# Quantised stage of a decoder kernel: W's row maxima from |W| times a row of smoothing factors, with splits and residual selection moved out of the stage

## Chip, cores and metric

One Trainium2 chip, all 8 cores (two dies of four). A batch row of the input goes to a pair of cores, and each core of a pair delivers one half of its 512 tokens. The metric is device time in microseconds of the slowest core, the median of three runs.

## What is computed

Three blocks in a row, each behind a residual connection: a two-layer retention decoder with feed-forward blocks, then a quantised expert (the place of the change), then a dense-plus-routed MLP. The quantised expert is called once with the expert's weight W (512 outputs by 512 inputs, the first 256 outputs "gate", the last 256 "up") and once with a second weight (512 by 256, "ctx"):

```
def _smooth_quant_linear(x, w):            # x: [T, D], w: [O, D]
    amax_x = max|x| over T                 # per column
    amax_w = max|w| over O
    s  = maximum(sqrt(maximum(amax_x, EPS) / maximum(amax_w, EPS)), EPS)
    xs = x / s ;  ws = w * s
    x_scale = maximum(max|xs| per row, EPS) / 127
    w_scale = maximum(max|ws| per row, EPS) / 127
    x_q = clip(round(xs / x_scale), -127, 127)
    w_q = clip(round(ws / w_scale), -127, 127)
    return x_q @ w_q.T * x_scale * w_scale.T

def _expert_forward(xe, guw, dw):
    gate, up = split(_smooth_quant_linear(xe, guw), 2)
    return _smooth_quant_linear(silu(gate) * up, dw)
```

## The kernel before

Every core holds 512 tokens of a batch row as four tiles of 128 rows (t = 0 to 3) in `resid`, and features as four groups of 128 (k = 0 to 3). Each matrix product of the decoder and the MLP is made of three products of fp32r halves (a rounded high part and the remainder), lines 195 to 197. So each loaded weight chunk has to be split first: ACT rounds one half of a chunk (L804), DVE subtracts (L1029), and POOL does the other half itself, a multiplication by one (`round_high`, L1517) and a subtraction (L1540). `split_in(17)` is the split of the MLP's second chunk, `WEIGHT_CHUNKS + 1`.

The order of the work is written out by hand: each of the four engines PE, DVE, ACT and POOL has its own in-order list, and semaphores join them. The lists are the `quant_first` and `quant_second` functions of each engine; in the order of the data, `quant_first` is:

- Both halves of the normalised rows are transposed on PE (L610); DVE takes the column maxima (L1314), and with W's column maxima from earlier it makes the ratio (L1321, L1323), POOL its root (L1596), DVE the factor `S_` (L1330) and its reciprocal `RS` (L1332).
- X side: ACT scales k = 0 and 1 out of PSUM (L947), DVE k = 2 and 3 (L1348). PE turns the scaled X back to rows (L627), DVE takes the row maxima of the four tiles (L1351) and makes `x_scale` and its reciprocal (L1337, L1339).
- W side: POOL multiplies the turned W by `S_` (L1614), PE turns it back (L634), DVE takes four row maxima (L1355), and again L1337, L1339.
- Rounding: ACT adds a large constant to X times the reciprocal, out of PSUM (L955, four tiles), then the same for W (L959). The constant is subtracted, with output in bf16, by POOL for tiles 0 and 1 (L1618 for X, L1621 for W) and by DVE for tiles 2 and 3 (L1359 for X, L1365 for W). PE transposes the integers (L644 for X, L657 for W), DVE clips them out of PSUM (L1362, L1368).
- The product is 16 matmuls (L666). DVE multiplies each 512-wide output tile by `x_scale` and by the row `q_row` of the `w_scale`s (L1377), which PE spreads from a column (L617) and ACT copies (L962). ACT takes the SiLU of the gate half (L965), DVE multiplies by the up half (L1381).

`keep_running` (L595) is a number of dummy matmuls of 512 columns. Between these steps there are pieces that the expert does not need: ACT and DVE select the core's own half of the residual (L952, then L1371 between W's clip and the first dequantisation), and POOL makes its half of `split_in(17)` after W's integers (L1517, L1540), ahead of the second root. `quant_second` repeats the pattern with a width of 256; its ratio, root and factor are L1321 to L1332 again, and it multiplies L975 and L1395 by them. `mlp_turn`, `mlp_head` and `route` follow.

## Time and profile before

| | |
|---|---|
| median of 3 runs | 534.59 us (534.18 to 534.74) |
| the profiled execution, its own time | 534.28 us |
| its span, slowest core (core 3) | 532.4 us (other cores 530.6 to 532.0) |
| busy share of the span: PE / DVE / ACT / POOL | 92% / 69% / 39% / 45% |
| the quantised stage, from the end of the decoder's last product to the MLP's first | 400.4 to 448.0 us |
| granted TensorE clock, mean of the core | 0.993 |

The span runs from the first to the last instruction of a core; the execution's own time is 1.9 us more. PE is the bound of the kernel as a whole, but its busy share falls in slices 31 to 34 of 40, which are the quantised stage; there the end is set by a chain through all four engines. Times below are microseconds from the start of the span on core 3.

### The profile page before, as it was taken

The page shows a single profiled execution, that of the slowest core. Times are in us where ns is not written, and L with a number is a line of the kernel's source. Part 1 is how long each engine was busy: PE and PEld are TensorE (multiplying, and loading weights), DVE is VectorE, ACT ScalarE, POOL GpSimd, SP SyncE. Part 2 cuts the span into 40 slices and gives each one's busy share as a digit, 9 for nine tenths or more (in the row PEclk, how much of TensorE's full clock was granted, in tenths as well). Part 3 has the DMA queues.
Part 4 walks back from the last instruction along what each step waited for, and adds up shares of the span by engine and source line. Part 5 has one row for each costly group of instructions (what it writes and reads, how often), then busy time and mean ns, then how long its engine had stood idle before and what let it go on. Part 6 is the DMA issues. An engine that isn't in the chain of part 4 may idle for free.

```text
span 532.4 us, 8721 instructions; the slowest of 8 cores (530.6 to 532.4 us)
## 1 busy us (share of the span) xinstructions
PE 490.5 (92%) x3480; PEld 439.8 (83%) x3480; DVE 366.0 (69%) x566; ACT 205.2 (39%) x391; POOL 242.3 (45%) x181
## 2 busy tenths in 40 slices
PE   0589999999999999999999999999997788999997
PEld 0588999888899988989998889999975445999996
DVE  4777766669656266667666696496566985699883
ACT  1254544463433133444445634153221641342320
POOL 2632662683363264226726733632514601565751
PEclk9999999999999999999999999999999899899999
DMA  7602200524223020013006382212020010045421
GB/s 221 201 2 97 103 1 9 228 81 156 82 79 100 21 79 1 1 71 125 4 4 235 117 298 100 80 70 89 12 96 14 19 61 2 7 164 187 195 82 41
DMA packets 10344, 47.07 MB, mean 88 GB/s; under 512 B 1728, under 2 KB 2112, under 8 KB 5952
## 3 DMA queue, kind: packets, MB, share of 16 engines
q1 hardware_dynamic: 10016, 46.42, 24.6%
q8 instruction: 28, 0.46, 0.4%
q10 hardware_dynamic: 288, 0.09, 0.1%
q14 instruction: 12, 0.10, 0.1%
HBM read 45.99 MB, written 0.52 MB: 87 GB/s over the span
## 4 chain that ended last, share of the span: by engine, by line
PE 70%; DVE 10%; POOL 8%; issue 7%; ACT 4%; DMA 1%; SPq 0%; POOLq 0%; ACTq 0%; DVEq 0%
PE bank L195 21%; PE bank L197 20%; PE bank L196 20%; PE bank L433 2%; PE bank L390 2%; POOL w_in L1540 1%; POOL ffn_hidden L1517 1%; POOL w_in L1517 1%; DMA resid<-x_rows_dram 1%; DVE x_rows L1068 1%; POOL rstd L1526 1%; DVE stats L1055 1%; DVE w_in L1029 1%; PE bank L417 1%; POOL w_in L1531 1%
## 5 line engine op out<-in xcount | busy, mean ns | idle before, releaser
L195 PE MATMUL bank<-x_turned,w_in 128*128 128x256 f32 x528 | 151.8, 287 | 0.4 <-issue 0.4
L196 PE MATMUL bank<-x_turned,w_in 128*128 128x256 f32 x528 | 150.0, 284 | 0.0
L197 PE MATMUL bank<-x_turned,w_in 128*128 128x256 f32 x528 | 149.9, 284 | 0.0
L195 PEld LDWEIGHTS bank<-x_turned,w_in 128*128 128x128 f32 x528 | 101.8, 193 | 2.5 <-ACT x_turned L1004 0.9
L196 PEld LDWEIGHTS bank<-x_turned,w_in 128*128 128x128 f32 x528 | 101.8, 193 | 0.9
L1517 POOL TENSOR_TENSOR ffn_hidden<-hidden,one 128x512 fp32r<-128x512 f32 x41 | 49.8, 1217 | 115.1 <-ACT hidden L924 77.3
L197 PEld LDWEIGHTS bank<-x_turned,w_in 128*128 128x128 f32 x528 | 101.8, 193 | 0.0
L1029 DVE TENSOR_TENSOR ffn_hidden<-hidden,ffn_hidden 128x512 fp32r<-128x512 f32 x41 | 53.8, 1321 | 47.7 <-POOL ffn_hidden L1517 47.7
L1540 POOL TENSOR_TENSOR w_in<-raw_in,w_in 128x1024 fp32r<-128x1024 f32 x25 | 64.6, 2582 | 2.0
L195 PE MATMUL bank<-w_out,ffn_hidden 128*128 128x512 f32 x164 | 64.7, 394 | 0.0
L196 PE MATMUL bank<-w_out,ffn_hidden 128*128 128x512 f32 x164 | 64.1, 391 | 0.0
L197 PE MATMUL bank<-w_out,ffn_hidden 128*128 128x512 f32 x164 | 63.9, 390 | 0.0
L924 ACT ACTIVATE hidden<-bank,params 128x256 f32<-128x256 f32 x64 | 30.2, 473 | 73.1 <-PE bank L197 73.1
L1517 POOL TENSOR_TENSOR w_in<-raw_in,one 128x1024 fp32r<-128x1024 f32 x25 | 47.5, 1900 | 3.2 <-DVE x_turned L1029 3.2
L1029 DVE TENSOR_TENSOR w_in<-raw_in,w_in 128x1024 fp32r<-128x1024 f32 x23 | 46.0, 1999 | 1.0 <-ACT w_in L804 0.8
L195 PE MATMUL bank<-w_in,x_turned 128*128 128x256 f32 x128 | 38.4, 300 | 4.3 <-DVE x_turned L1029 4.1
L1029 DVE TENSOR_TENSOR w_out<-raw_out,w_out 128x1024 fp32r<-128x1024 f32 (+2 forms) x27 | 37.6, 1391 | 4.5 <-ACT w_out L810 4.4
L810 ACT ACTIVATE w_out<-raw_out 128x1024 fp32r<-128x1024 f32 (+2 forms) x25 | 30.0, 1200 | 27.1 <-PE bank L197 27.1
L196 PE MATMUL bank<-w_in,x_turned 128*128 128x256 f32 x128 | 36.9, 288 | 0.0
L197 PE MATMUL bank<-w_in,x_turned 128*128 128x256 f32 x128 | 36.8, 288 | 0.0
L1526 POOL TENSOR_TENSOR rstd<-var_eps,minus_half 128x2 f32<-128x2 f32 (+1 forms) x17 | 11.6, 685 | 55.0 <-DVE var_eps L1063 54.8
L197 PEld LDWEIGHTS bank<-w_out,ffn_hidden 128*128 128x128 f32 x164 | 30.8, 188 | 6.7
(201 smaller groups left out, 928.1 us busy)
## 6 DMA issues: line engine op xcount, KB each, us to landing
raw_in<-wa_mlp_dram SPq DMA_DIRECT2D x9, 1024.0 KB, 6.7
raw_in<-wa_attn_dram SPq DMA_DIRECT2D x8, 1024.0 KB, 5.8
raw_in<-wa_ffn_dram SPq DMA_DIRECT2D x8, 1024.0 KB, 8.5
raw_out<-wb_ffn_dram SPq DMA_DIRECT2D x8, 1024.0 KB, 5.8
raw_out<-wb_mlp_dram SPq DMA_DIRECT2D x9, 512.0 KB, 4.6
raw_out<-wb_attn_dram SPq DMA_DIRECT2D x8, 256.0 KB, 3.5
quant_area_attn<-quant_w_dram SPq DMA_DIRECT2D x1, 1024.0 KB, 6.7
quant_area_attn<-x_rows_dram SPq DMA_DIRECT2D x1, 1024.0 KB, 11.7
```

The lines of the kernel that those rows point to most:

```text
L195: pe.matmul(out_, wh, vh, start=start, stop=False)
L196: pe.matmul(out_, wh, vl, start=False, stop=False)
L197: return pe.matmul(out_, wl, vh, start=False, stop=stop)
L390: mm = pe.matmul(bank[2 + r][:, j * HALF:HALF + j * P], kT[rows, n % 2, kp, keys], qT[rows, n % 2, qp, rest], start=(kp, qp) == (0, 0), st ...
L417: mm = pe.matmul(o[:, rest], vH[:, n % 2, t, r, :, :].rearrange("p s n -> p (s n)"), S_diag[:, r, 0, cols], start=t == 0 and h == 0, stop= ...
L433: mm = pe.matmul(bank[5][:, at_:at_ + HEAD], yT[:, r, t * P:(t + 1) * P], centre[:, :], start=True, stop=True)
L810: act.activation(WB[:, g % 2, 0, 0:n], rawB[:, g % 2, 0:n], ACT.Copy).then_inc(s["wb_hi"], 1)
L924: act.activation(hid[:, ft, :], bank[ft][:, 0:HALF], ACT.Gelu_apprx_tanh, bias=b1[:, l * CHUNKS + c, ft:ft + 1]).then_inc(s["f_gelu"], 1)
L1029: return dve.tensor_tensor(dst, full, f(hi), ALU.subtract)
L1517: return pool.tensor_tensor(hi, full, one[:, 0:1].to_broadcast([P, n]), ALU.mult)
L1526: pool.tensor_tensor(rstd[:, cols], ve[:, cols], mhalf[:, cols], ALU.pow).then_inc(s["norm_pow"], 1)
L1540: pool.tensor_tensor(WA[:, g % 2, 1, 0:WSPLIT], rawA[:, g % 2, 0:WSPLIT], f(WA[:, g % 2, 0, 0:WSPLIT]), ALU.subtract).then_inc(s["wa_lo_po ...
```

## The change

- **W's row maxima.** PE spreads the four columns of `S_` to a row of 512 in bank 2 (new L626). Before that, in the last layer's items 5 and 6, ACT has put |W| in the place of W's rows (L953, two instructions of 128x1024). DVE multiplies |W| by the row and takes the maximum in one call (L1374, four of 128x512, which the build makes into two instructions each), and does so ahead of X's row maxima.
- **W before X** in all that follows: ACT rounds W tiles 0 to 2, then X's four; DVE rounds W's tile 3 itself out of PSUM (L1382); POOL and DVE make W's integers first (L1644, L1386), then X's (L1647, L1392). PE turns W back with 12 transposes, and with 4 more once the fused operations have released bank 2.
- **Narrower dequantisation.** Only the gate half is multiplied by `q_row` (L1401, 256 wide). The up half stays in PSUM and is multiplied by `x_scale` and the SiLU's result (L1405). The `w_scale` of the up columns goes into the second call's smoothing instead: one small multiplication ahead of the ratio and one after the reciprocal.
- **Splits and residual selection.** POOL's `split_in(17)` goes ahead of the stage. ACT's first half of the selection goes ahead of it too, its second half (L962) is a multiplication on ACT in the stage, and the sum is on POOL (L1651) after X's integers.

The core of the diff:

```diff
@@ PE
-                for t in range(TT):
+                for t in part:
                     mm = pe.matmul(o[:, t * P:(t + 1) * P], qs[:, WS, t:t + 1].to_broadcast([P, P]), ident[:, :], start=True, stop=True)
...
                 keep_running(bank[2], 12)
+                pe.wait_ge(s["qs_s"], 1)
+                for k in range(KT):
+                    mm = pe.matmul(bank[2][:, k * P:(k + 1) * P], qs[:, S_, k:k + 1].to_broadcast([P, P]), ident[:, :], start=True, stop=True)
+                mm.then_inc(s["qs_row"], 1)
...
+                pe.wait_ge(s["qw_rowmax"], TT)
+                for k in range(KT):
+                    mm = pe.transpose(bank[W_BACK_BANKS[-1]][:, k * P:(k + 1) * P], wT[:, k, (TT - 1) * P:TT * P], ident[:, :])
+                mm.then_inc(s["qw_back"], 1)
...
+                scale_row(bank[5], range(QI // P))
+
+                pe.wait_ge(s["qx_round"], 3)
+                keep_running(bank[7], 3)
@@ ACT
+                if last and i in (5, 6):
+                    half = qw_rows[1][:, HT * (i - 5):HT * (i - 4), :]
+                    act.wait_ge(s["qw_turned"], 4)
+                    act.activation(half, half, ACT.Abs).then_inc(s["qw_abs"], 1)
...
-                act.activation(X2[:, :, :], X[:, 0:HT, :], ACT.Copy, scale=own[:, 0:1]).then_inc(s["x2_first"], 1)
+                act.wait_ge(s["qx_back"], TT)
+                act.activation(q_sT[:, HT:TT, :], X[:, HT:TT, :], ACT.Copy, scale=own[:, 1:2]).then_inc(s["x2_second"], 1)
@@ DVE
+                if st == 2:
+                    dve.tensor_tensor(qs[:, AX_, 0:K], qs[:, AX_, 0:K], qs[:, WS, K:2 * K], ALU.mult).then_inc(s["qs_up"], 1)
+                    dve.wait_ge(s["qs_up"], 1)
...
+                for t in range(TT):
+                    dve.tensor_tensor_reduce(out=qw_rows[1][:, t, :], in0=qw_rows[1][:, t, :], in1=bank[2][:, :], scale=1.0, scalar=0.0,
+                                             op0=ALU.mult, op1=ALU.max, accum_out=qs[:, WM, t:t + 1]).then_inc(s["qw_rowmax"], 1)
+                row_scales(1, "qw", TT, WM, WS, WR)
...
-                for t in range(TT):
-                    dve.wait_ge(s["qw_back"], t + 1)
-                    dve.tensor_reduce(qs[:, WM, t:t + 1], bank[QUANT_BANKS[t]][:, :], AX.X, ALU.max, apply_absolute_value=True).then_inc(s["qw_rowmax"], 1)
...
-                dve.scalar_tensor_tensor(out=X2[:, :, :], in0=X[:, HT:TT, :], scalar=own[:, 1:2], in1=X2[:, :, :],
-                                         op0=ALU.mult, op1=ALU.add).then_inc(s["x2_picked"], 1)
...
-                        dve.scalar_tensor_tensor(out=q_h[:, t, :], in0=bank[2 + t][:, :], scalar=qs[:, XS, t:t + 1], in1=q_row,
-                                                 op0=ALU.mult, op1=ALU.mult).then_inc(s["q_deq"], 1)
+                        dve.scalar_tensor_tensor(out=q_h[:, t, 0:QI], in0=bank[2 + t][:, 0:QI], scalar=qs[:, XS, t:t + 1],
+                                                 in1=q_row[:, 0:QI], op0=ALU.mult, op1=ALU.mult).then_inc(s["q_deq"], 1)
@@ POOL
+            split_in(WEIGHT_CHUNKS + 1)
             for t in range(HT):
                 norm_pow("qn", 1 + t, (t,))
...
-            split_in(WEIGHT_CHUNKS + 1)
+            pool.wait_ge(s["x2_first"], 1)
+            pool.wait_ge(s["x2_second"], 1)
+            pool.wait_ge(s["qx_int"], 2)
+            pool.tensor_tensor(X2[:, :, :], X2[:, :, :], q_sT[:, HT:TT, :], ALU.add).then_inc(s["x2_picked"], 1)
```

How the order moves, at three places. DVE from the scaling of X (the first row) to the product; `bank` is PSUM, `quant_area_attn` W's rows and X's rounded rows, `quant_area_h` the integers. Before:

```order
L1348 TENSOR_SCALAR quant_area_xt<-bank,quant_scales 128x512 x2
L1351 TENSOR_REDUCE quant_scales<-bank 128x1 x4
L1337 TENSOR_SCALAR quant_scales<-quant_scales 128x4
L1339 RECIPROCAL quant_scales<-quant_scales 128x4
L1355 TENSOR_REDUCE quant_scales<-bank 128x1 x4
L1337 TENSOR_SCALAR quant_scales<-quant_scales 128x4
L1339 RECIPROCAL quant_scales<-quant_scales 128x4
L1359 TENSOR_SCALAR quant_area_h<-quant_area_attn 128x512 x2
L1362 TENSOR_SCALAR quant_area_h<-bank 128x1024 x2
L1365 TENSOR_SCALAR quant_area_h<-quant_area_attn 128x512 x2
L1368 TENSOR_SCALAR quant_area_h<-bank 128x1024 x2
L1371 SCALAR_TENSOR_TENSOR x_affine<-resid,own_half,x_affine 128x1024
```

And now, from the last of the four fused operations on:

```order
L1374 ISA quant_area_attn,quant_scales<-quant_area_attn,bank 128x512
L1374 ISA quant_scales 128x1
L1359 TENSOR_SCALAR quant_scales<-quant_scales 128x4
L1361 RECIPROCAL quant_scales<-quant_scales 128x4
L1379 TENSOR_REDUCE quant_scales<-bank 128x1 x4
L1359 TENSOR_SCALAR quant_scales<-quant_scales 128x4
L1361 RECIPROCAL quant_scales<-quant_scales 128x4
L1382 TENSOR_SCALAR quant_area_attn<-bank,quant_scales 128x512
L1386 TENSOR_SCALAR quant_area_h<-quant_area_attn 128x512 x2
L1389 TENSOR_SCALAR quant_area_h<-bank 128x1024 x2
L1392 TENSOR_SCALAR quant_area_h<-quant_area_attn 128x512 x2
L1395 TENSOR_SCALAR quant_area_h<-bank 128x1024 x2
```

The fused operations stand ahead of X's maxima, one more rounding stands ahead of the first integers, and the selection L1371 is gone. On POOL, from the decoder's last `round_high` to the second root, before:

```order
L1517 TENSOR_TENSOR ffn_hidden<-hidden,one 128x512 x2
L1526 TENSOR_TENSOR rstd<-var_eps,minus_half 128x1 x2
L1596 TENSOR_TENSOR quant_scales<-quant_scales,plus_half 128x4
L1614 TENSOR_TENSOR quant_w_turned<-quant_w_turned,quant_scales 128x512 x4
L1618 TENSOR_TENSOR quant_area_h<-quant_area_attn,magic 128x512 x2
L1621 TENSOR_TENSOR quant_area_h<-quant_area_attn,magic 128x512 x2
L1517 TENSOR_TENSOR w_in<-raw_in,one 128x1024
L1540 TENSOR_TENSOR w_in<-raw_in,w_in 128x1024
L1596 TENSOR_TENSOR quant_scales<-quant_scales,plus_half 128x2
```

and now:

```order
L1542 TENSOR_TENSOR ffn_hidden<-hidden,one 128x512 x2
L1542 TENSOR_TENSOR w_in<-raw_in,one 128x1024
L1565 TENSOR_TENSOR w_in<-raw_in,w_in 128x1024
L1551 TENSOR_TENSOR rstd<-var_eps,minus_half 128x1 x2
L1621 TENSOR_TENSOR quant_scales<-quant_scales,plus_half 128x4
L1640 TENSOR_TENSOR quant_w_turned<-quant_w_turned,quant_scales 128x512 x4
L1644 TENSOR_TENSOR quant_area_h<-quant_area_attn,magic 128x512 x2
L1647 TENSOR_TENSOR quant_area_h<-quant_area_attn,magic 128x512 x2
L1651 TENSOR_TENSOR x_affine<-x_affine,quant_area_xt 128x1024
L1621 TENSOR_TENSOR quant_scales<-quant_scales,plus_half 128x2
```

The split has moved ahead of the three roots and the multiplications, and the sum of the selection stands where the split was. PE between the dummy matmuls and the product, before:

```order
L595 MATMUL bank<-ident_bf 128x512 x12
L627 MATMUL bank<-ident,quant_area_xt 128x128 x16
L634 MATMUL bank<-ident,quant_w_turned 128x128 x16
L595 MATMUL bank<-ident_bf 128x512 x3
L644 MATMUL bank<-ident_bf,quant_area_h 128x128 x16
L617 MATMUL bank<-ident,quant_scales 128x128 x4
L595 MATMUL bank<-ident_bf 128x512 x3
L657 MATMUL bank<-ident_bf,quant_area_h 128x128 x16
L595 MATMUL bank<-ident_bf 128x512 x5
L666 MATMUL bank<-quant_area_h 128x512 x16
```

and now:

```order
L595 MATMUL bank<-ident_bf 128x512 x12
L626 MATMUL bank<-ident,quant_scales 128x128 x4
L631 MATMUL bank<-ident,quant_area_xt 128x128 x16
L638 MATMUL bank<-ident,quant_w_turned 128x128 x12
L643 MATMUL bank<-ident,quant_w_turned 128x128 x4
L651 MATMUL bank<-ident_bf,quant_area_h 128x128 x16
L617 MATMUL bank<-ident,quant_scales 128x128 x2
L595 MATMUL bank<-ident_bf 128x512 x3
L663 MATMUL bank<-ident_bf,quant_area_h 128x128 x16
L595 MATMUL bank<-ident_bf 128x512 x5
L673 MATMUL bank<-quant_area_h 128x512 x16
```

Three dummy matmuls fewer stand between the transposes of the scaled W and those of the first integers, and the integers of W (L651) come ahead of those of X (L663).

## Rows read from the trace of the kernel before

**Rows 1.** The page, its first line.

```profile
span 532.4 us, 8721 instructions; the slowest of 8 cores (530.6 to 532.4 us)
```

**Rows 2.** Chain that ended last: start us, us, engine, what it writes, line.

```profile
409.86 2.50 DVE quant_scales L1351 x4
412.76 2.38 DVE quant_scales L1355 x4
...
423.37 7.02 issue
```

**Rows 3.** Timeline, DVE: start us, us, operation, output<-inputs, count [idle before <-releaser].

```profile
407.44 1.41 DVE L1348 TENSOR_SCALAR quant_area_xt<-bank,quant_scales 128x512 f32<-128x512 f32 x2
415.17 0.54 DVE L1337 TENSOR_SCALAR quant_scales<-quant_scales 128x4 f32<-128x4 f32 x1
415.84 0.73 DVE L1359 TENSOR_SCALAR quant_area_h<-quant_area_attn 128x512 bf16<-128x512 f32 x2
418.36 2.81 DVE L1365 TENSOR_SCALAR quant_area_h<-quant_area_attn 128x512 bf16<-128x512 f32 x2
421.54 1.29 DVE L1368 TENSOR_SCALAR quant_area_h<-bank 128x1024 bf16<-128x1024 bf16 x2 [0.38 <-PE bank L657]
422.75 1.70 DVE L1371 SCALAR_TENSOR_TENSOR x_affine<-resid,own_half,x_affine 128x1024 f32<-128x1024 f32 x1
427.02 0.74 DVE L1377 SCALAR_TENSOR_TENSOR quant_area_xt<-bank,quant_scales,hidden 128x512 f32<-128x512 f32 x1
428.24 0.43 DVE L1381 TENSOR_TENSOR quant_area_attn<-quant_area_attn,quant_area_xt 128x256 f32<-128x256 f32 x1 [0.15 <-ACT quant_area_attn L965]
430.00 0.16 DVE L1321 TENSOR_TENSOR quant_scales<-quant_scales 128x2 f32<-128x2 f32 x1
```

**Rows 4.** Timeline, POOL.

```profile
399.57 0.56 POOL L1526 TENSOR_TENSOR rstd<-var_eps,minus_half 128x1 f32<-128x1 f32 x1 [10.45 <-DVE var_eps L1063]
407.28 4.03 POOL L1614 TENSOR_TENSOR quant_w_turned<-quant_w_turned,quant_scales 128x512 f32<-128x512 f32 x4 [0.28 <-DVE quant_scales L1330]
413.65 2.04 POOL L1618 TENSOR_TENSOR quant_area_h<-quant_area_attn,magic 128x512 bf16<-128x512 f32 x2 [2.34 <-ACT quant_area_attn L955]
416.81 2.04 POOL L1621 TENSOR_TENSOR quant_area_h<-quant_area_attn,magic 128x512 bf16<-128x512 f32 x2 [1.13 <-ACT quant_area_attn L959]
418.81 2.07 POOL L1517 TENSOR_TENSOR w_in<-raw_in,one 128x1024 fp32r<-128x1024 f32 x1
420.96 2.41 POOL L1540 TENSOR_TENSOR w_in<-raw_in,w_in 128x1024 fp32r<-128x1024 f32 x1
```

**Rows 5.** Timeline, PE.

```profile
409.99 2.03 PE L634 MATMUL bank<-ident,quant_w_turned 128*128 128x128 f32 x16
414.30 0.82 PE L595 MATMUL bank<-ident_bf 128*128 128x512 bf16 x3 [2.28 <-ACT quant_area_attn L955]
417.12 1.92 PE L617 MATMUL bank<-ident,quant_scales 128*128 128x128 f32 x8
422.98 3.61 PE L666 MATMUL bank<-quant_area_h 128*128 128x512 bf16 x16 [0.28 <-DVE quant_area_h L1368]
```

**Rows 6.** Timeline, ACT.

```profile
412.80 2.78 ACT L955 ACTIVATE quant_area_attn<-bank,magic,quant_scales 128x512 f32<-128x512 f32 x4 [3.05 <-DVE quant_scales L1339]
415.96 2.78 ACT L959 ACTIVATE quant_area_attn<-bank,magic,quant_scales 128x512 f32<-128x512 f32 x4 [0.38 <-DVE quant_scales L1339]
```

**Rows 7.** One line's instructions, L1365: duration ns min/median/max, first and last start us.

```profile
L1365 DVE TENSOR_SCALAR quant_area_h<-quant_area_attn x2: 777/1444/2111, 418.4 to 419.1; 128x512 bf16<-128x512 f32 x2
```

**Rows 8.** Stretches: length, busy us of PE, PEld, DVE, ACT, POOL (x count), PE clock, DMA.

```profile
415.20:418.60 3.40, 3.00 (x22) 2.66 (x20) 2.79 (x7) 3.02 (x5) 2.27 (x3) 0.53 0.00 0
418.60:422.00 3.40, 2.54 (x25) 1.75 (x25) 3.02 (x3) 2.02 (x3) 3.32 (x3) 0.97 0.00 0
...
453.80:456.10 2.30, 2.30 (x23) 2.30 (x23) 0.88 (x2) 1.98 (x2) 1.27 (x2) 1.00 0.00 0
456.10:459.50 3.40, 3.40 (x19) 3.40 (x19) 3.33 (x5) 0.03 (x1) 3.32 (x2) 0.54 0.00 0
```

More of the change, by code:

```diff
@@ L948, in quant_first @@
                                    scale=qs[:, RS, k:k + 1]).then_inc(s["qx_scaled"], 1)
-                act.wait_ge(s["masks_loaded"], 16 * MASKS)
-                act.wait_ge(s["ln_low"], KT // 2 * 4 * LAYERS)
-                act.activation(X2[:, :, :], X[:, 0:HT, :], ACT.Copy, scale=own[:, 0:1]).then_inc(s["x2_first"], 1)
+                act.wait_ge(s["qx_back"], TT)
+                act.activation(q_sT[:, HT:TT, :], X[:, HT:TT, :], ACT.Copy, scale=own[:, 1:2]).then_inc(s["x2_second"], 1)
+                act.wait_ge(s["qw_recip"], 1)
+                for t in range(TT - 1):
+                    act.wait_ge(s["qw_back"], t + 1)
+                    act.activation(qw_rows[1][:, t, :], bank[W_BACK_BANKS[t]][:, :], ACT.Identity, scale=qs[:, WR, t:t + 1],
+                                   bias=magic[:, 0:1]).then_inc(s["qw_round"], 1)
                 act.wait_ge(s["qx_recip"], 1)
@@ L956, in quant_first @@
                                    bias=magic[:, 0:1]).then_inc(s["qx_round"], 1)
-                act.wait_ge(s["qw_recip"], 1)
-                for t in range(TT):
-                    act.activation(qw_rows[1][:, t, :], bank[QUANT_BANKS[t]][:, :], ACT.Identity, scale=qs[:, WR, t:t + 1],
-                                   bias=magic[:, 0:1]).then_inc(s["qw_round"], 1)
                 act.wait_ge(s["qr_row"], 1)
-                act.activation(q_row, bank[6][:, :], ACT.Copy).then_inc(s["qr_copied"], 1)
+                act.activation(q_row[:, 0:QI], bank[5][:, 0:QI], ACT.Copy).then_inc(s["qr_copied"], 1)
                 for t in range(TT):
@@ L998, in _ @@
             act.activation(R[:, 0, :, :], Rraw[:, :, :], ACT.Copy).then_inc(s["r_hi"], 1)
+            act.wait_ge(s["ln_low"], KT // 2 * 4 * LAYERS)
+            act.wait_ge(s["qn_rows"], 1)
+            act.activation(X2[:, :, :], X[:, 0:HT, :], ACT.Copy, scale=own[:, 0:1]).then_inc(s["x2_first"], 1)
             quant_first()
```

77 lines of the change are left out of this document (41 added, 36 removed).

## Prediction

> **What bounds the kernel now.** I read the page first: the span of 532.4 us [rows 1] is almost everywhere full PE work that this change does not touch. Only the quantised stage, 400.4 to 448.0, has a chain through all engines, so I read the chain of waits there. It runs through DVE's two sets of row maxima, 2.50 us for X at 409.86 and 2.38 for W at 412.76 [rows 2]. After that it is misleading: it follows POOL's list to the second root and names 7.02 us of "issue" [rows 2], in which POOL only waits for data. So from 415 on I went by the timelines of DVE, POOL, PE and ACT. Four things are to be seen there:
>
> - DVE's small scale operation (128x4) at 415.17 takes 0.54 us where such operations take 0.16 [rows 3]. It ends at 415.71, just when POOL's pair from 413.65 ends (415.69) [rows 4].
> - DVE's two subtractions from W at 418.36 take 2.81 us, the same two from X at 415.84 take 0.73 [rows 3]; the longer single one is 2.11 us [rows 7]. POOL is busy throughout, up to `split_in(17)` at 418.81 and 420.96 [rows 4].
> - So the clips start only at 421.54, 0.37 after the last subtraction ends at 421.17, and the product at 422.98 [rows 3, 5], 1.81 after it.
> - DVE then spends 1.70 us on the residual selection, 422.75 to 424.45 [rows 3].
>
> **The sum, up to the product.** I rebuild the stage from 408.85, where DVE's last X scaling ends (407.44 + 1.41) [rows 3]. Everything before that stays.
>
> 1. *Fused multiply-and-maximum, four.* No such instruction is in the trace. The main one reads one input from PSUM, one from SBUF, and has a small second one behind it. Lower bound: the pitch of the plain maxima, 2.38 / 4 = 0.60 [rows 2]. Upper bound: half rate or held up by POOL. Doubling the 0.60 and adding a small operation of 0.16 makes 1.36; the held-up subtraction of 2.11 [rows 7] is the far end. I take 0.75, the nearest row with two inputs (0.74) [rows 3]: its overlap with its neighbour should pay for most of the second instruction. 4 x 0.75 = 3.0, so W's maxima end at 411.85. The row of factors costs PE four matmuls of the kind that took 1.92 us at a low clock [rows 5], half of that at full clock, between 407.2 and 408.2. DVE is not ready for it before 408.85: nothing on the path.
> 2. *W's rounding on ACT* starts 0.44 after the maxima end, as X's did (412.36 to 412.80) [rows 2, 6]: 412.3. W has been turned back by then: before, 16 transposes ended at 412.02 [rows 5], now 12, gated by POOL's last multiplication at 411.31 [rows 4].
> 3. *POOL's W integers* start 0.85 after ACT's first (412.80 to 413.65) [rows 4, 6]: 413.15 to 415.2.
> 4. *X's maxima* (2.50) run from 412.2 to 414.7. Their small scale operation then meets POOL's pair as it did before and ends with it, 415.2. ACT's X rounding begins 0.27 after (415.69 to 415.96) [rows 4, 6]: 415.5, and POOL's X integers may start at 416.3.
> 5. *W's integers on DVE.* DVE rounds W's tile 3 (about 0.7), 415.35 to 416.05, subtracts tile 2 (0.4) to 416.4, and POOL, waiting since 416.3, goes first: 1.02 for one tile, to 417.4. DVE's tile 3 ends at 417.7. This is the same alternation as at 418.36.
> 6. W's clips 418.1 to 419.4 (0.37, 1.29 [rows 3]); X's two subtractions free of POOL, 0.73, to 420.03; product 1.81 later at **421.84**, against 422.98: **-1.14**.
>
> Here lies the choice: with `split_in(17)` still behind the integers, step 6 would have met it. The Trainium skill, page SBUF — State Buffer, section "Who interferes with whom", calls the pair of ports that DVE and GpSimd share an exclusive lock, which a DVE instruction with at most one SBUF input outside the two-port modes does not take; by it the fused operations run free of POOL's multiplications and step 1 stays near its lower end. The trace agrees for the other side of the rule: 0.54 and 2.81 us where 0.16 and 0.73 are normal.
>
> **After the product.** Before, the last wide dequantisation began at 427.02, although PE ended at 426.59 (422.98 + 3.61) [rows 3, 5]: DVE was late by 0.43, from the selection and from four operations of 0.74. The selection is gone from DVE, the dequantisation is half as wide (0.43, the row of 256 [rows 3]), and the multiplication by the up half stays at 0.43. Saved: 0.43 and 0.74 - 0.43 = 0.31, together **-0.74**. In `quant_second` two small operations are added, one ahead of the root and one ahead of ACT's scaling, each 0.16 [rows 3] and 0.04 to the next: **+0.40**.
>
> **At no cost.** `split_in(17)` (2.07 + 2.41) goes where POOL idles 10.45 us before 399.57 [rows 4]; it may hold up DVE's last split of the hidden layer by 1.9 us, which PE needs only 4 us later. The two |W| on ACT stand between GELUs with gaps of a microsecond or more. POOL's sum of the selection (2.41 at most) starts at 420.0 and ends 7 us before the second root. If any of these covers failed, its price would be its own length.
>
> Sum: -1.14 - 0.74 + 0.40 = **-1.48 us**. The profiled execution took 534.28, so 532.8; it stands 0.31 below the median of 534.59. For the median I forecast **533.1**.
>
> **The rivals.**
>
> *A. TensorE stays at its lower level (22%, 534.9).* After the idle 2.28 us from 412.02 [rows 5] the granted clock fell: 0.53 of full over 415.2 to 418.6, that is 1.2 GHz for nearly all of it, with PE busy 3.00 of 3.40 us, and 0.97 afterwards [rows 8]. The changed list idles there too and has less to do behind it, in pieces of four transposes a microsecond apart. If the clock then comes back only near 422, PE is the late one: from 417.7 a transposition group (0.4), the two scale matmuls (0.96), three dummies at 0.45 (3.61 / 16, doubled) and 16 X transposes (1.7, below the 2.03 of fp32 ones [rows 5]) end at 422.1, the clips and the product follow at 423.6. That is 1.8 later than my sum. For it: the sparse list. Against: X's transposes and dummies fill PE from 418 on.
>
> *B. The router's fall of the clock is avoided (14%, 531.5).* Behind narrow router matmuls (453.8 to 456.1) the clock averages 0.54 over 456.1 to 459.5 [rows 8], a loss of 3.4 x 0.46 = 1.6 us. A stage that ends 1 to 2 us earlier shifts this work; whether the fall follows it the trace cannot say. If it is missed, 533.1 - 1.6.
>
> *C. The fused operation is the new bound (10%, 535.3, slower).* In the place of W's maxima, at 408.85, every later step hangs on it. At 1.3 us each (half rate, or alternating with POOL's multiplications, which are busy to 411.31 [rows 4]) it adds 4 x 0.55 = 2.2. It decides from 0.75 + 1.48 / 4 = 1.12 us on. For: it was never measured here and is two instructions. Against: it has one input in PSUM, and DVE's other such operations run at 0.74 beside anything. The Trainium skill, page Vector Engine (DVE) Microarchitecture Reference, section "Points that are easy to get wrong", says that the scalar-tensor-tensor shape with two non-bf16 SBUF sources runs at half throughput, as no port is left for the accumulator; taken over to this operation it gives this rival, taken literally it does not apply, since the factors lie in PSUM. No run here shows it yet.
>
> *D. The low clock lasts through the product (5%, 538.5):* A, and 16 products at twice 3.61 us.
>
> *E. The early split does not vanish (3%, about 534.6):* POOL's split delays the decoder's last products by over a microsecond, so that stage loses what the other gains.
>
> **How the numbers follow.** My forecast has 46%, A 22%, B 14%, C 10%, D 5%, E 3%. About 0.2%, 1.07 us, is what a measurement of this kernel can tell from no change: faster is below 533.52, slower above 535.66. The forecast's own range is 532.4 to 533.9 (POOL or DVE first in step 5 is worth 0.6, the fused operation 0.6 to 0.9 is worth 0.6 either way); three quarters of it, 36%, are faster. With B and a little of A that is 0.53. Slower: D, a part of C and of A, 0.12. The rest, 0.35, lies between. 531.3 to 535.5 leaves out D, half of B's lower side and the tails of C.
>
> **What would show it.** Right: the fused operations at 0.7 to 0.8 apart from 408.85, the small X scale ending with POOL's W integers, DVE's last two subtractions at 0.73 together, the product at about 421.8, the last multiplication by up 5.0 after it instead of 5.7, the MLP's first matmul at 446.5 instead of 448.0. Wrong: fused operations over 1.1 us (C); a clock below full after 418.6 and PE as the releaser of the clips (A, D); a clock at 1.00 behind the router (B); later decoder products before 400 (E).

## The result and the profile after

The median of 20 runs is 533.35 us, against 534.54 for 20 runs of the kernel before on the same chips; the ratio is 0.9976, with a 95% interval of 0.9967 to 0.9984. So the change makes the kernel 0.24% faster, between 0.16 and 0.33%: just beyond what the prediction took as measurable. 533.1 was forecast. The profiled execution took 532.78 us, the number that the prediction's sum gave for it (532.8). That agreement is luck in part: several of its terms were wrong, and errors of both signs cancelled.

The page of the kernel after begins with:

```profile
span 531.0 us, 8735 instructions; the slowest of 8 cores (527.7 to 531.0 us)
```

Before, the eight cores lay within 1.8 us [rows 1]; now they lie 3.3 apart. Core 3 was the slowest before and stands at 529.9 now; the slowest now is core 7. I read core 3 first, against its own rows of before. DVE's timeline on core 3 after the change (columns as in rows 3); the last X scaling ends at 409.25, where it ended at 408.85 before:

```profile
409.16 0.68 DVE L1374 CUSTOM_DVE_ANT_0 quant_area_attn<-quant_area_attn,bank 128x512 f32<-128x512 f32 x1
409.76 0.08 DVE L1374 DVE_READ_ACCUMULATOR2_ANT quant_scales<- 128x1 f32 x1
409.76 0.68 DVE L1374 CUSTOM_DVE_ANT_0 quant_area_attn<-quant_area_attn,bank 128x512 f32<-128x512 f32 x1
...
412.01 2.45 DVE L1379 TENSOR_REDUCE quant_scales<-bank 128x1 f32<-128x512 f32 x4
414.50 0.61 DVE L1359 TENSOR_SCALAR quant_scales<-quant_scales 128x4 f32<-128x4 f32 x1
...
415.87 0.75 DVE L1386 TENSOR_SCALAR quant_area_h<-quant_area_attn 128x512 bf16<-128x512 f32 x2
417.00 1.29 DVE L1389 TENSOR_SCALAR quant_area_h<-bank 128x1024 bf16<-128x1024 bf16 x2 [0.38 <-PE bank L651]
418.21 0.93 DVE L1392 TENSOR_SCALAR quant_area_h<-quant_area_attn 128x512 bf16<-128x512 f32 x2
420.62 1.29 DVE L1395 TENSOR_SCALAR quant_area_h<-bank 128x1024 bf16<-128x1024 bf16 x2 [1.48 <-PE bank L663]
...
426.03 1.06 DVE L1405 SCALAR_TENSOR_TENSOR quant_area_attn<-bank,quant_scales,quant_area_attn 128x256 f32<-128x256 f32 x2
...
428.23 0.69 DVE L1412 TENSOR_REDUCE quant_scales<-bank 128x2 f32<-128x512 f32 x1 [0.55 <-PE bank L684]
```

POOL's timeline on the same core:

```profile
413.04 2.04 POOL L1644 TENSOR_TENSOR quant_area_h<-quant_area_attn,magic 128x512 bf16<-128x512 f32 x2 [1.34 <-ACT quant_area_attn L966]
416.21 2.31 POOL L1647 TENSOR_TENSOR quant_area_h<-quant_area_attn,magic 128x512 bf16<-128x512 f32 x2 [1.13 <-ACT quant_area_attn L970]
```

And PE's:

```profile
414.22 0.38 PE L651 MATMUL bank<-ident_bf,quant_area_h 128*128 128x128 bf16 x4 [1.49 <-POOL quant_area_h L1644]
415.13 0.40 PE L651 MATMUL bank<-ident_bf,quant_area_h 128*128 128x128 bf16 x4 [0.53 <-POOL quant_area_h L1644]
416.34 0.73 PE L651 MATMUL bank<-ident_bf,quant_area_h 128*128 128x128 bf16 x8 [0.81 <-DVE quant_area_h L1386]
416.91 0.90 PE L617 MATMUL bank<-ident,quant_scales 128*128 128x128 f32 x4
417.60 1.49 PE L595 MATMUL bank<-ident_bf 128*128 128x512 bf16 x3
418.88 1.89 PE L663 MATMUL bank<-ident_bf,quant_area_h 128*128 128x128 bf16 x16
...
421.96 3.63 PE L673 MATMUL bank<-quant_area_h 128*128 128x512 bf16 x16
...
427.38 0.59 PE L595 MATMUL bank<-ident_bf 128*128 128x512 bf16 x2
427.81 0.38 PE L684 MATMUL bank<-ident,quant_area_attn 128*128 128x128 f32 x2
```

Four things are to be seen. The fused operations lie 0.61 apart. The last two subtractions (L1392) take 0.93 instead of 2.81 [rows 3]. But the clips behind them (L1395) now wait 1.48 us, and for PE: its list from 416.34 on runs slowly. And behind the product DVE's last column maximum waits 0.55, also for PE (L684). The stretches of core 3 (columns as in rows 8):

```profile
413.70:417.10 3.40, 1.54 (x18) 1.12 (x19) 2.95 (x8) 2.35 (x4) 2.27 (x3) 1.00 0.00 0
417.20:420.60 3.40, 3.40 (x24) 2.57 (x23) 1.94 (x4) 2.49 (x4) 2.61 (x3) 0.50 0.02 5
450.00:465.00 15.00, 15.00 (x119) 14.51 (x118) 9.57 (x10) 6.46 (x8) 8.13 (x5) 1.00 0.11 37
```

PE ran the first of them at the full 2.4 GHz, with work for 1.54 of 3.40 us, and the second, in which it was never idle, at 1.2. From 450 to 465, where the clock averaged 0.54 for a while before [rows 8], it stays at 1.00. Core 7 differs from core 3 in both places:

```profile
414.30:421.00 6.70, 5.97 (x34) 4.34 (x35) 4.14 (x9) 4.20 (x6) 4.65 (x3) 0.50 0.01 2
455.30:458.50 3.20, 3.20 (x17) 3.20 (x17) 3.13 (x5) 0.00 (x0) 3.12 (x2) 0.50 0.00 0
```

To compare cores and kernels I cut each core's span at four instructions: the end of DVE's last X scaling, the first matmul of the product, the end of the second column maximum, and the MLP's first matmul. For before and after, from the timelines of the profiled executions, in us:

| | to the X scaling | to the product | to the 2nd maximum | to the MLP | to the end | span |
|---|---|---|---|---|---|---|
| before, core 3 | 408.85 | 14.13 | 6.99 | 18.06 | 84.4 | 532.4 |
| after, core 3 | 409.25 | 12.71 | 6.96 | 18.12 | 82.9 | 529.9 |
| after, core 6 | 408.98 | 11.61 | 6.96 | 18.11 | 84.3 | 530.0 |
| after, core 7 | 407.93 | 13.58 | 6.94 | 18.12 | 84.4 | 531.0 |

Before, all cores had 14.13 to 14.36 in the second column and 84.35 to 84.53 in the last. After, the second column lies between 11.61 (core 6, no low clock in the stage) and 13.58 (core 7, a low stretch twice as long as on core 3), and the last is 82.9 on six cores, 84.3 and 84.4 on cores 6 and 7. The first column moves by -0.1 to +1.0 from core to core; the shift is there within the first 45 us already, holds to about 0.1 us up to the stage, and appears in every kernel below, so I take it for a chance of each execution. On core 6 a low clock belongs to it (0.66 of full over 27 to 32 us, where core 3 has 1.00).

The metric takes the slowest of eight such draws. Runs in which one die was several per cent slower at a lower clock are left out of the comparisons. Over the others (26 of before, taken beside the first experiments, and 18 of after), the core in the middle fell from 531.46 to 529.16 us in the mean, 2.3 us; the slowest fell only from 532.72 to 531.24, 1.5 us.

### The profile page after: what moved, and what is told of

It reads as the page before. It is cut to its first block, busy times and chain, and to the rows that moved or that the text cites. A ratio compares the mean times of both kernels' runs of the same rounds, so it can differ in the third digit from the quotient of the medians.

```text
span 531.0 us, 8735 instructions; the slowest of 8 cores (527.7 to 531.0 us)
## 1 busy us (share of the span) xinstructions
PE 491.7 (93%) x3481; PEld 440.7 (83%) x3481; DVE 365.4 (69%) x572; ACT 207.9 (39%) x393; POOL 245.5 (46%) x182
## 4 chain that ended last, share of the span: by engine, by line
PE 70%; DVE 11%; issue 7%; POOL 7%; ACT 3%; DMA 1%; POOLq 0%; ACTq 0%; DVEq 0%
PE bank L195 21%; PE bank L197 20%; PE bank L196 20%; PE bank L433 2%; PE bank L390 2%; POOL ffn_hidden L1542 1%; DVE stats L1069 1%; DVE x_rows L1082 1%; POOL w_in L1565 1%; POOL rstd L1551 1%; DVE w_in L1043 1%; PE bank L417 1%; POOL w_in L1556 1%; POOL y_rstd L1546 1%; DMA resid<-x_rows_dram 1%
## 5 line engine op out<-in xcount | busy, mean ns | idle before, releaser
L1043 DVE TENSOR_TENSOR ffn_hidden<-hidden,ffn_hidden 128x512 fp32r<-128x512 f32 x41 | 55.5, 1362 | 47.7 <-POOL ffn_hidden L1542 47.7
L197 PEld LDWEIGHTS bank<-w_out,ffn_hidden 128*128 128x128 f32 x164 | 30.8, 188 | 6.7
L195 PEld LDWEIGHTS bank<-w_out,ffn_hidden 128*128 128x128 f32 x164 | 30.9, 188 | 6.1 <-issue 0.4
```

Of the source, the lines that this page charges most:

```text
L195: pe.matmul(out_, wh, vh, start=start, stop=False)
L197: return pe.matmul(out_, wl, vh, start=False, stop=stop)
L1043: return dve.tensor_tensor(dst, full, f(hi), ALU.subtract)
```

## The experiments

The four columns above are used throughout; "before" or "after" names the kernel that an edit starts from. All kernels compute the whole reference.

**The split alone.** The kernel before, with `split_in` of the MLP's first chunk moved ahead, and nothing else.

```diff
                     ffn_item(l, i)
+            split_in(WEIGHT_CHUNKS + 1)
             for t in range(HT):
...
-            split_in(WEIGHT_CHUNKS + 1)
             quant_root(2, QI // P)
```

> The kernel before, with only POOL's split_in(17) moved ahead of the stage. Theory 1 (POOL's split held DVE up): DVE's two subtractions from W fall from 2.81 us to about 1.1 (only the first one still meets POOL's integer pair), the selection from 1.70 to about 1.2, the product starts 1.3 to 1.7 us earlier after the last X scaling than the 14.13 us of before (422.98 - 408.85); the time falls by 1.3 to 1.7 us, ratio 0.997. Theory 2 (PE at its lower clock would have been late anyway): the subtractions get shorter but the product starts less than 1 us earlier, ratio 0.998 to 1.000. If the router's fall of the clock also goes, another 1.6 us.

It took 533.67 us against 534.44, ratio 0.9986 (0.9977 to 0.9995). On five cores the low stretch lasted beyond the X transposes, over the scale matmuls (L617) behind them, and the product came after 13.28 to 13.66 us. On core 5, where it ended as the scale matmuls began, and on cores 3 and 7, which had none in the stage, it came after 12.43 or 12.50. So both theories held, each on its cores. DVE's timeline on core 1:

```profile
417.71 1.11 DVE L1365 TENSOR_SCALAR quant_area_h<-quant_area_attn 128x512 bf16<-128x512 f32 x2
420.17 1.29 DVE L1368 TENSOR_SCALAR quant_area_h<-bank 128x1024 bf16<-128x1024 bf16 x2 [1.34 <-PE bank L657]
421.37 1.27 DVE L1371 SCALAR_TENSOR_TENSOR x_affine<-resid,own_half,x_affine 128x1024 f32<-128x1024 f32 x1
```

The two subtractions fell from 2.81 to 1.11 and the selection from 1.70 to 1.27 [rows 3], so it was POOL's split that had drawn them out. What was gained was partly taken back at once by PE, 1.34 us in front of the clips: with DVE early, the low clock that had cost nothing becomes the bound. All cores still end 84.4 us after the MLP's first matmul.

**PE's gaps filled.** The kernel after, with more dummy matmuls on PE in its gaps between 411 and 415, behind waits for ACT's roundings. They change no data.

```diff
+                pe.wait_ge(s["qw_round"], 1)
+                keep_running(bank[1], 5)
                 pe.wait_ge(s["qw_round"], 2)
                 for t in range(TT):
+                    if t in (1, 2):
+                        pe.wait_ge(s["qw_round"], 3)
+                        keep_running(bank[5], 1 + t)
```

> The changed kernel, with 10 dummy matmuls in PE's three gaps between the transposes of the scaled W and those of W's integers (5 ahead of the first, 2 and 3 ahead of the next two tiles). Theory 1 (the low clock made PE late for X's integers): granted clock 1.00 over the whole quantised stage on all cores, PE's 2 scale matmuls, 3 dummies and 16 X transposes take 0.5 + 0.65 + 0.9 us instead of 0.9 + 1.3 + 1.7, DVE waits under 0.5 us for its X clips instead of 1.48 to 1.99, and the product starts 1.1 us (cores with one low stretch) to 1.7 us (the core with two) earlier; spread between cores smaller; time 1.2 to 2 us below the changed kernel. Theory 2 (DVE and POOL bound it): product within 0.3 us of the changed kernel's 12.7 us after the last X scaling (421.96 - 409.25).

It took 532.47 us (532.05 to 533.31) against 534.44, ratio 0.997 (0.9958 to 0.9982). The product came after 11.60 to 11.84 us on all eight cores. Stretches of core 1:

```profile
410.00:424.00 14.00, 13.06 (x85) 6.90 (x86) 11.49 (x27) 8.31 (x14) 6.84 (x6) 1.00 0.00 1
450.00:453.00 3.00, 3.00 (x29) 3.00 (x29) 1.45 (x2) 2.00 (x2) 1.84 (x2) 1.00 0.00 0
453.20:456.40 3.20, 3.20 (x17) 3.20 (x16) 3.13 (x5) 0.00 (x0) 3.12 (x2) 0.50 0.00 0
```

DVE's timeline on core 1, and then PE's:

```profile
415.44 1.29 DVE L1394 TENSOR_SCALAR quant_area_h<-bank 128x1024 bf16<-128x1024 bf16 x2 [0.38 <-PE bank L656]
416.65 0.93 DVE L1397 TENSOR_SCALAR quant_area_h<-quant_area_attn 128x512 bf16<-128x512 f32 x2
417.95 1.29 DVE L1400 TENSOR_SCALAR quant_area_h<-bank 128x1024 bf16<-128x1024 bf16 x2 [0.38 <-PE bank L668]
```

```profile
416.62 1.41 PE L668 MATMUL bank<-ident_bf,quant_area_h 128*128 128x128 bf16 x16
...
419.30 3.63 PE L678 MATMUL bank<-quant_area_h 128*128 128x512 bf16 x16 [0.19 <-DVE quant_area_h L1400]
```

With the clock at 1.00 through the stage the wait for PE before the last clips is 0.38, the ordinary one, not 1.48, and the X transposes take 1.41, not 1.89. That is the low clock's price in the changed kernel: 12.45 to 13.58 against 11.61, or 0.8 to 2.0 us by core. The time of the slowest core hardly shows it: the ratio is 0.9970 against 0.9976 for the kernel after, well within the two intervals, where 1.2 to 2 us had been expected. Behind the router the cores divide three ways: 82.9 or 83.0 us to the end (cores 4, 6, 7), 84.4 (1, 2, 3, 5) and 86.0 (core 0, low for twice as long), so more cores lost time there than in the profiled execution of the kernel after.

**Plain maxima.** The kernel after, with W turned back in full and four plain reductions as before; the row of factors is left out, and |W|, which ACT still writes, is not used.

```diff
-                for t in range(TT):
-                    dve.tensor_tensor_reduce(out=qw_rows[1][:, t, :], in0=qw_rows[1][:, t, :], in1=bank[2][:, :], scale=1.0, scalar=0.0,
-                                             op0=ALU.mult, op1=ALU.max, accum_out=qs[:, WM, t:t + 1]).then_inc(s["qw_rowmax"], 1)
+                for t in range(TT):
+                    dve.wait_ge(s["qw_back"], t + 1)
+                    dve.tensor_reduce(qs[:, WM, t:t + 1], bank[W_BACK_BANKS[t]][:, :], AX.X, ALU.max, apply_absolute_value=True).then_inc(s["qw_rowmax"], 1)
```

> The changed kernel with W's maxima taken by four plain reductions of the turned-back W (as in the kernel before), still ahead of X's; no row of factors, |W| is computed but not used. Theory 1 (the fused operation is worth what it need not wait for: POOL's four multiplications and PE's transposes): DVE idles from 409.2 to about 412, W's maxima end 2.4 to 2.8 us later, and so does everything down to the product; time 2 to 2.7 us above the changed kernel, ratio to before 1.000 to 1.003. Theory 2 (the low clock of PE covers it): the product moves by less than 1.5 us.

It took 536.63 us, ratio 1.0042 (1.0026 to 1.0059), slower than the kernel before. All cores had a low stretch of twice the usual length in the stage, and the product came after 15.25 to 16.30. To have the fused operation's worth without the clock, I put the same edit on the kernel with filled gaps:

> e2 with W's maxima by four plain reductions of the turned-back W instead of the fused operation. Theory 1 (the fused operation's worth is the wait for POOL's four multiplications, 2.8 us): reductions from 2.9 to 5.3 us after the last X scaling, product at 14.4 to 14.6 on cores that stay at full clock, against 11.61. So of the 4.5 us that the plain form lost in e3 (16.1 against 11.6) about 2.9 are the wait and 1.6 the low clock. Theory 2 (something else hides it): under 13.5.

That took 535.79, ratio 1.0027 (1.0017 to 1.0037). On its cores without a low stretch in the stage (1, 4, 6) the product came after 14.49 to 14.73, against 11.61 to 11.84 with the fused operation: 2.9 us. On the other five the clock fell in the stage although the same dummies stood there. DVE's timeline on core 6 shows it whole:

```profile
407.07 1.41 DVE L1367 TENSOR_SCALAR quant_area_xt<-bank,quant_scales 128x512 f32<-128x512 f32 x2
411.37 2.49 DVE L1370 TENSOR_REDUCE quant_scales<-bank 128x1 f32<-128x512 f32 x4 [2.88 <-PE bank L634]
```

The reductions themselves are as fast as the fused ones (2.49 for four). What the fused operation saves is the wait of 2.88 for W to be scaled and turned back, and only because W's maxima now stand first; the kernel before hid most of that wait under X's maxima [rows 2].

**The dummies behind the product.** The kernel after, and then the kernel before, each without the two dummies ahead of each pair of transposes that follows the product.

```diff
                 for t in range(TT):
-                    keep_running(bank[7], 2)
                     pe.wait_ge(s["q_act"], t + 1)
```

> The changed kernel without the 2 dummy matmuls ahead of each of the four pairs of transposes behind the product (8 in all). Theory 1 (PE's own list bounds this part, which is why the narrower dequantisation gave nothing): DVE's second column maximum comes 0.5 to 0.7 us earlier after the product's start, 6.3 to 6.5 us instead of 6.96, and the time falls by as much if the clock stays at 1.00 behind it. Theory 2 (DVE or ACT bound it): nothing moves. A risk for both: with less work PE may fall to its lower level between here and the second product, which would cost 0.5 to 1 us.

> The kernel before, without the 8 dummies behind the product. Theory 1 (there DVE's wide dequantisation was the bound as well, PE's dummies only just beside it): from the product to the second maximum 6.99 falls by at most 0.3 us, since the last multiplication by up ended 5.69 after the product and transposes and maximum need 1.0 behind it. Theory 2 (PE's dummies were the bound before too, and DVE had slack): 6.3 to 6.4 us as in the changed kernel without them, and then the narrower dequantisation is worth nothing at all.

On the kernel after the third column fell from 6.94-6.96 to 6.33-6.34, and on the two cores that had 6.73 to 6.11 or 6.12: 0.61 on every core. The time was 533.08 us, ratio 0.9974 (0.9965 to 0.9984); no difference from the kernel after (0.9976) can be told from it. In the profiled execution core 1 had a long low stretch behind the router, 85.9 us to the end, which set the time. PE's timeline on core 3 now shows transposes that wait for data, where those of the kernel after stood behind dummies:

```profile
422.69 0.70 PE L683 MATMUL bank<-ident,quant_area_attn 128*128 128x128 f32 x4
423.83 1.01 PE L683 MATMUL bank<-ident,quant_area_attn 128*128 128x128 f32 x4 [0.43 <-DVE quant_area_attn L1404]
```

On the kernel before the same edit gave 0.08 (6.99 to 6.91) and no difference in time, ratio 0.9999 (0.9989 to 1.0009). So the bound changed hands there: DVE before, PE's own list after. Without the dummies on either side the change is worth 6.91 - 6.34 = 0.57 us in this column. This run also has a core whose clock stayed at 1.00 through the stage. Its core 1, and below it core 3 of the kernel before:

```profile
410.00:424.00 14.00, 9.18 (x68) 5.24 (x67) 13.10 (x21) 7.45 (x11) 8.56 (x7) 1.00 0.06 12
```

```profile
410.00:424.00 14.00, 10.18 (x74) 7.17 (x73) 12.91 (x21) 7.45 (x10) 9.82 (x8) 0.88 0.00 0
```

Both reached the product in 14.13 us. Before the change the low clock cost the stage nothing.

**The router spread.** The 24 narrow matmuls of the router (8 columns each) no longer stand in a row: each of its 8 triples follows one of the first 8 triples of the next MLP chunk. On the kernel after and on the kernel before:

```diff
                             mm = split_product(pe, o, hl(w, r, k, slice(ft * P, (ft + 1) * P)), hl(XT2, k), k == 0, k == KT - 1)
+                            if j == 1 and r == 0:
+                                t_, k_ = parts.pop(0)
+                                rr = split_product(pe, bank[4][:, t_ * EXPERTS:(t_ + 1) * EXPERTS], hl(XT2, k_, slice(t_ * P, (t_ + 1) * P)),
+                                                   hl(R, k_), k_ == 0, k_ == KT - 1)
+                                if not parts:
+                                    rr.then_inc(s["r_logits"], 1)
...
-                if j == 0:
-                    route()
-                else:
+                if j:
                     mlp_out(j - 1)
```

> The changed kernel, with the router's 24 narrow matmuls (8 columns each) not in one block but as 8 triples, one behind each of the first 8 triples of the MLP's second head. Theory 1 (the block of narrow matmuls brings the low clock behind it, by chance of its place in time, and that alone makes 82.9 or 84.4 or 85.9 us from the MLP's first matmul to the end of a core): no low stretch between 450 and 465 us on any core, 82.9 us on all 8, the rest as in the changed kernel; time 531.3 to 532.2, and a smaller spread of the runs. Theory 2 (the fall has another cause): low stretches there on one to three cores as before, 84.4 on them. Risk: the logits come 3 us later, so that DVE splits the next chunk later and PE waits for it: over 83 us on all cores.

> The kernel before, with the same spread of the router's matmuls. Theory 1: the low stretch near 457 us is gone on all 8 cores, 82.9 instead of 84.4 us from the MLP's first matmul to the end, 14.1 us to the product unchanged; time 1.5 us below before, ratio 0.997: as much as the whole change brought. Theory 2: ratio 1.000.

From the kernel after: 531.64 us against 534.38, ratio 0.9946 (0.9933 to 0.9958). From the kernel before: 533.13, ratio 0.9976 (0.9966 to 0.9985), as much as the whole change under study. In both, all eight cores take 82.8 to 83.1 us from the MLP's first matmul to the end, and no core has a low stretch behind the router. Core 1 of the first:

```profile
417.60:420.80 3.20, 3.20 (x21) 2.29 (x21) 1.82 (x5) 2.19 (x3) 2.41 (x3) 0.50 0.02 5
450.00:465.00 15.00, 15.00 (x119) 14.51 (x118) 8.34 (x10) 6.48 (x8) 8.12 (x5) 1.00 0.08 6
```

In the second, the product came after 14.13 to 14.14 us on cores with a low stretch in the stage (5) and without one (0, 1, 3, 6, 7), and after 14.35 both with (4) and without (2). That is the same finding as above, now within one run.

**The split put back.** The kernel with filled gaps, with `split_in` behind POOL's X integers and ahead of its sum of the selection.

```diff
-            split_in(WEIGHT_CHUNKS + 1)
             for t in range(HT):
...
+            split_in(WEIGHT_CHUNKS + 1)
             pool.wait_ge(s["x2_first"], 1)
```

> The changed kernel with PE's gaps filled (e2, where the product comes 11.61 us after the last X scaling at full clock), and POOL's split_in(17) back in the stage, behind X's integers and ahead of the selection's sum. Theory 1 (POOL and DVE take turns, whoever waits goes next): DVE's two subtractions from X rise from 0.93 to about 2.8 us, the second of them waits out the 1.9 us of POOL's multiplication, and the product comes at 13.4 to 13.6; time 1.9 us above e2. Theory 2 (only the instruction that meets POOL at its start is held): under 0.5 us.

It took 533.14 us, ratio 0.9979 (0.9969 to 0.9989), and the product came after 13.31 to 13.54, 1.70 later than with the split ahead. DVE's timeline and POOL's on core 1:

```profile
416.69 2.62 DVE L1397 TENSOR_SCALAR quant_area_h<-quant_area_attn 128x512 bf16<-128x512 f32 x2
```

```profile
414.69 2.31 POOL L1651 TENSOR_TENSOR quant_area_h<-quant_area_attn,magic 128x512 bf16<-128x512 f32 x2 [1.13 <-ACT quant_area_attn L975]
416.96 2.07 POOL L1547 TENSOR_TENSOR w_in<-raw_in,one 128x1024 fp32r<-128x1024 f32 x1
```

POOL starts the split at 416.96, while DVE's subtractions are on their way, and they take 2.62 us instead of 0.93. The clock was at 1.00 throughout the stage. The ratio rose only from 0.9970 (gaps filled) to 0.9979: this time no core had a low stretch behind the router (82.9 or 83.0 us to the end on all eight).

**All three.** The kernel after with filled gaps, without the dummies behind the product and with the router spread.

> The changed kernel with the three edits together: PE's gaps filled, no dummies behind the product, router spread. If the three are independent: product 11.6 us after the last X scaling, second maximum 6.34 after it, 18.1 to the MLP, 82.9 to the end on all 8 cores, no low clock from 400 us on; that is 119.0 us against 123.6 of before and 120.8 to 122.5 of the changed kernel; time 529.8 to 530.6, ratio 0.992. If the clock falls somewhere else instead, 531 to 532.

It took 530.13 us (530.01 to 530.63) against 534.38, ratio 0.9922 (0.9909 to 0.9936): faster than both kernels. The columns are 11.61 to 11.83, 6.11 to 6.35, 18.1 and 82.8 to 82.9 on all cores, and the cores lie 2.3 us apart, no more than their first columns do. Core 7, its slowest:

```profile
410.00:424.00 14.00, 13.04 (x92) 7.40 (x90) 11.59 (x28) 8.36 (x12) 8.74 (x8) 1.00 0.00 1
424.00:450.00 26.00, 21.42 (x133) 13.33 (x132) 18.36 (x46) 7.07 (x16) 3.32 (x4) 1.00 0.00 1
450.00:465.00 15.00, 15.00 (x118) 14.51 (x118) 9.72 (x11) 7.24 (x8) 9.42 (x6) 1.00 0.13 46
```

## Why the prediction was right in its number and wrong in its steps

**Step 1, the fused operation: right kind, wrong size.** It was put at 0.75 and came at 0.61, with its small second instruction (0.08) beside the next one. W's maxima ended 2.42 us after the X scaling, not 3.0. Rival C fell with this: half rate would have been a pitch of 1.2 us, twice the plain maximum's. POOL's multiplications ran beside them to 411.71 (407.67 + 4.04, where they took 4.03 before) and neither held the other up. By the rule of the Trainium skill (SBUF — State Buffer, "Who interferes with whom"), a DVE instruction with at most one SBUF input, outside the two-port modes, does not contend with GpSimd; the trace agrees. The half rate that the Trainium skill (Vector Engine (DVE) Microarchitecture Reference, "Points that are easy to get wrong") gives for the scalar-tensor-tensor shape with two non-bf16 SBUF sources did not show in this operation, which has one of its sources in PSUM.

**Steps 2 and 3: right.** ACT began W's rounding 0.51 after the maxima ended (411.67 to 412.18, forecast 0.44), and POOL its integers 0.86 after that (413.04, forecast 0.85).

**Step 4: right, but early by 0.5.** X's maxima took 2.45, and the small scale operation again ended with POOL's pair (415.11 and 415.08); it took 0.61 for a 128x4 tile.

**Step 5, POOL goes first: wrong.** The prediction let POOL's first X integer in ahead of DVE's second W subtraction, 1.02 us, and had W's integers ready 8.85 us after the X scaling. DVE did both in 0.75 (415.87 to 416.62, that is 7.37 after), and it was POOL that was drawn out, 2.31 instead of 2.04 for two. In the rows of these runs the one that started first took its usual time, and the other was drawn out. DVE's second subtraction on core 3, and the second one of core 1 with the split put back:

```profile
416.20 0.42 DVE L1386 TENSOR_SCALAR quant_area_h<-quant_area_attn 128x512 bf16<-128x512 f32 x1
```

```profile
417.20 2.11 DVE L1397 TENSOR_SCALAR quant_area_h<-quant_area_attn 128x512 bf16<-128x512 f32 x1
```

The first started less than 0.01 us ahead of POOL (416.21), on all eight cores alike, and ran its usual 0.42. The second started 0.24 behind POOL's split (416.96), and took 2.11. The forecast had POOL at 7.45 us after the X scaling and this subtraction at 7.55; they came at 6.96 and 6.95. So the step hung on a race of 0.1 us that no row of before could settle. With step 1 this brought X's subtractions to an end at 9.89 instead of 11.18. For DVE and POOL alone the product was then due at 11.61 instead of 12.99, as the filled gaps show: the change was worth 2.52 us on that path, not 1.14.

**Where that gain comes from.** Moving the split is 1.70 of it, shown twice: alone, on the kernel before (14.13 to 12.43 on cores without the low clock), and in the changed kernel, undone (11.61 to 13.31). The remaining 0.82 is a difference, and no run takes it apart: it holds the fused operation, W's maxima put first and DVE's extra rounding. The fused operation and the order belong together, as without the fused operation this order loses 2.9.

**Rival A came true on seven cores of eight.** It had 22%. On core 3 the low stretch lay at 417.2 to 420.6. The low clock was in the trace of before too [rows 8], but hidden: DVE had been held up by POOL for longer than PE was slow. The change took that cover away. PE's late part has the shape that the rival gave, and nearly its sizes: the two scale matmuls, which the trace shows as four, took 0.90 (forecast 0.96), three dummies 1.49 (1.35), the 16 transposes 1.89 (1.7). What differs is where it begins: DVE being ahead, PE's last W group started 7.09 after the X scaling (416.34) instead of 8.85, so the product came at 12.71 and not at the rival's 14.75. The low clock took back 0.8 to 2.0 us of the 2.52. On core 3 it took 1.10 (12.71 - 11.61), near the 1.38 by which the forecast's own sum had been too careful (12.99 - 11.61), and so the product came 1.42 earlier than before where 1.14 was forecast. Two misses stand behind that closeness. (A small slip besides: three quarters of 46% are 34.5%, not 36%, so the chance of a faster kernel was 0.52 by its own terms.)

**After the product: wrong.** -0.74 was forecast, and -0.03 came. DVE's part was as worked out: its last multiplication by the up half ended 5.13 after the product's start on core 3, forecast 5.0. But the prediction did not lay PE's list beside it. The product ends at 425.59, and four times two dummies and a pair of transposes take 4 x 0.65 = 2.60 more, to 428.19, where DVE's last maximum begins (428.23). Without the dummies the column is 6.34; by the forecast, 6.99 - 0.74 = 6.25. So the step that failed is the overlap: PE's list behind the product was put at nothing, and it took up all of the saving but 0.03.

**The second quantisation: its price was right, but most of it was given back.** From the second maximum to the second product it took 8.97 us before and 9.38 after, +0.41 for the forecast +0.40. But DVE then started 0.35 sooner behind the matmuls. PE and DVE before:

```profile
438.94 1.02 PE L716 MATMUL bank<-quant_area_h 128*128 128x512 bf16 x4
...
439.99 1.41 DVE L1419 SCALAR_TENSOR_TENSOR quant_area_attn<-bank,quant_scales,hidden 128x512 f32<-128x512 f32 x2 [1.20 <-PE bank L716]
```

and after, both on core 3:

```profile
438.30 1.02 PE L723 MATMUL bank<-quant_area_h 128*128 128x512 bf16 x4
...
439.00 1.41 DVE L1444 SCALAR_TENSOR_TENSOR quant_area_attn<-bank,quant_scales,hidden 128x512 f32<-128x512 f32 x2 [0.84 <-PE bank L723]
```

1.05 against 0.70 from the first matmul to DVE's start. Before, DVE started only behind the fourth matmul (439.96), after, already behind the second, with the same instructions and waits in both programs. So the fourth column was 18.06 to 18.08 in every variant of the kernel before and 18.11 to 18.13 in every variant of the changed one. Why is open.

**Rival B came true on six cores of eight**, and for them by 1.5 us (forecast 1.6). But the metric takes the slowest core, and cores 6 and 7 kept the fall. Core 3 went 532.4 + 0.4 (start) - 1.42 - 0.03 + 0.06 - 1.5 = 529.9; core 7, with the long low stretch in the stage and the fall behind the router, ended at 531.0. The prediction treated B as a thing that happens or not; it happens by core.

**The early split cost nothing, as forecast, though not unseen.** It drew out DVE's last two operations of the hidden layer to 3.82 us together, from 2.13, but PE's first X transposes of the stage (L610) came at 403.11 instead of 402.73, which is the 0.4 by which that core had been late all along. Rival E did not happen, nor did D: the product took 3.63 us.

## What to carry to other kernels

When a change frees an engine in a stage with several, write down the list of every engine that waits for it or that it waits for, at the clock that engine has there: the next bound was already in the trace, as a low clock that cost nothing and as dummies that nobody waited for. Filling the gaps ahead of a low TensorE clock can remove it, and its price is learnt by doing so, not from the kernel as it is. It has to be looked at again for each order of work: the same dummies kept the clock up on all cores with the fused operation, and on three of eight with the plain maxima. Where the slowest of eight cores counts, a loss that hits some cores in each execution has to be removed on all of them before the time shows it: here three small edits of that kind, put on the changed kernel, brought its ratio to the kernel before from 0.9976 to 0.9922, more than twice what the change itself had brought.

## What had not been expected of the hardware

- The same low stretch costs nothing or up to 2 us. With PE at 1.2 GHz in the stage, the product came after 14.13 us before, as it did at 2.4; after, it came 0.8 to 2.0 later than at 2.4.
- Behind 24 matmuls of 8 columns, during which PE is busy without a gap (3.00 of 3.00 us), the clock fell on all cores of every kernel with the old stage, for 1.5 us each. With the new stage it fell on 2 to 7 of 8 cores in most variants, on none in one (82.9 to 83.0 to the end, with the split put back), and on single cores for twice as long (3.0 us). With the matmuls spread among wide ones it fell on none of 24 cores in three kernels. What decides it for a single core is open: a stage that ended 1.7 us earlier in the kernel before still had it.
- A multiply-and-maximum over 128x512 fp32 with one source in PSUM has the pitch of a plain maximum (0.61), its accumulator read included.
- Whether DVE or POOL is drawn out goes with which of them started first, down to a lead of less than 0.01 us. DVE did two subtractions in 0.75 where its second had started just ahead of POOL (which took 2.31 for its 2.04), but needed 2.62 to 3.01 for two of the same size where POOL's split had started 0.24 ahead of the second.
- The stage's start (the end of the X scaling) differs by up to 2.7 us between the cores of one execution (406.7 to 409.4 without the dummies behind the product), though all run the same program. That is more than the change moved.
